# Neighbour maximum: gathers in six pairs, nine ring slots blanked by ScalarE, a tree by threes

## The chip, the cores and the metric

The kernel runs on one core of one Trainium2 chip. The metric is the device time of one launch in microseconds (us): the median of the runs shown. Other engines' names here: PE is TensorE, DVE is VectorE, ACT is ScalarE, POOL is GpSimd, SP is SyncE.

## The reference, cut to what matters

x is 8192 x 128 in float32, adj is a symmetric 8192 x 8192 int32 matrix of 0 and 1 with a full diagonal and about 0.4% ones, so some 33 neighbours in a row. Four layers follow each other, each with a residual sum and a layer norm. The change touches only the first one, the maximum over neighbours; layers 1 to 3 are graph attention layers over the same adj.

```
def _L0_gnn_ref(X, adj):
    neg = jnp.finfo(X.dtype).min
    mask = adj != 0
    def body(_, mrows):
        vals = jnp.max(jnp.where(mrows[:, :, None], X[None, :, :], neg), axis=1)
        has_nbr = jnp.any(mrows, axis=1)
        return (None, jnp.where(has_nbr[:, None], vals, jnp.zeros((), X.dtype)))
    _, out = lax.scan(body, None, mask.reshape(n // CHUNK, CHUNK, n))
    return out.reshape(n, f)

x = _layernorm(x + _L0_gnn_ref(x, adj), axis=-1)
x = _layernorm(x + _L1_gnn_ref(x, W1, a1, adj, 8192), axis=-1)
x = _layernorm(x + _L2_gnn_ref(adj, x, W2, a2), axis=-1)
x = _layernorm(x + _L3_gnn_ref(x, adj, W3, a3), axis=-1)
```

## The kernel before, in words

`neighbour_max` goes through adj in 64 tiles of 128 rows. All five engines run the same sequence of phases, one a tile, and in a phase eight steps, e = 0 to 7. SP loads adj in quarters of 1 MB. The 8192 columns of a row are taken in 64 blocks of 128. Of each block the first neighbour of a row is handled by PE, and what it holds beyond that one is fetched by gathers:

- **The sums.** In step e of a phase PE transposes eight blocks of the tile (L474, `tp`), ACT turns them into 0/1 in fp8 (L430, `stage`), PE marks the first neighbour in each block (L493, `first_ps`), ACT keeps it (L417, `lone`), PE multiplies it with x split in three bf16 parts (six matmuls of 128x512, L507, `sums`), and DVE takes the maximum into `top` (L607, in `pair`). `sums` exists once: PE's `sum_pair` waits for `sums_used`, which DVE's L607 of the step before gives, and L607 waits for `sums_ready`. So the six matmuls and L607 take turns.
- **The gathers.** The neighbours beyond the first of a block are found from codes and counts (PE, L486, `tally`). DVE sorts the codes of the tile in between its L607s (the lines from L686 to L774) and writes up to 24 row numbers to `idx`. POOL then fetches the rows of x with an indirect DMA for each of 24 slots of `ring` (L356, 128 rows x 128 floats a slot). Slots 0 to 11 are always fetched, in the order 6 to 11 and then 0 to 5; slots 12 to 14 always; slots 15-16, 17-18 and 19-23 are three conditional groups (`SIZES` = 12, 3, 2, 2, 5), each fetched only if a row needs it (`need_i`), and otherwise set to -3e38 by a POOL memset (L392). DVE reduces the ring with a tree of maxima: `larger` (L612) and `into` (L619), the latter into `nm` (named X in the profile).

The gathers of tile s are done in POOL's `tile(s)`; DVE reduces them in its phase t = s + 3 (`old` = t - 3), which is also when PE transposes tile t. The waits that link them are `upper_free` and `lower_free` (DVE has read slots 6-11, 0-5), `rest_free` (DVE has read slot 12, at the end of the tree), `gathered` (slots 0-11 have landed), and `rest_ready`, which POOL gives in `report()` once slots 12-23 have landed or are blanked. `follow(part)` makes POOL wait until PE has made `part` of the steps of the phase (`transposed`). In `phase` of DVE, tree operations and sorting operations are interleaved by hand with the calls `step(0)` to `step(7)`, each an L607.

Of the kernel before, what the change touches and what calls it, by code (L numbers as in the profile page):

```python
# [13 lines left out]
ACT = mybir.ActivationFunctionType  # L14
AXX = mybir.AxisListType.X

P = 128
N = 8192
F = 128
T = N // P  # L20
# [5 lines left out]
TOP_BIT = 2.0 ** WORD  # L26
MORE = 8
DEEP = 4
SLOTS = 24
SIZES = (12, 3, 2, 2, 5)  # L30
GROUPS = len(SIZES)
FIRST = [sum(SIZES[:g]) for g in range(GROUPS)]
SURE = 2
HALF = SLOTS // 2
LATER = 2
NEED_AT = 2
SRT = (SLOTS + 7) // 8 * 8
CI = 512
NC = N // CI
# [39 lines left out]
def hold(eng, sem, value):  # L79


    eng.wait_ge(sem, value)
    if not isinstance(value, int):
        eng.sem_inc(SPARE[0], 1)
# [96 lines left out]
def neighbour_max(nc, x, adj, mask_t, x_ext, nm, deg, consts, constants):  # L181
# [14 lines left out]
    with ExitStack() as ctx:  # L196
# [36 lines left out]
        turned_ps = tp[1][:, :, :].rearrange("p a b -> p (a b)").bitcast(F32)  # L233
        need_ps = tp[1][0:1, 0, 0:8].bitcast(F32)
        high = keys[:, 0:NW]
        low_half = adjb[:, :, :].bitcast(BF16).rearrange("p h (n two) -> p h n two", two=2)[:, :, :, 0]

        constants_on_pool, constants_on_vector, again = constants(merged)
# [32 lines left out]
        lower_free = sem("lower_free")  # L271
        rest_free = sem("rest_free")
        gathered = sem("gathered")
        blanked = sem("blanked")
        rest_ready = sem("rest_ready")
        missed_ready = sem("missed_ready")
# [52 lines left out]
        @block.gpsimd  # L329
        def _(pool):  # L330

            constants_on_pool(pool)
            pool.wait_ge(adj_in[PIECES - 1], 16)
            blocks = lambda ap: ap.rearrange("(a two p) f -> a two p f", two=2, p=P)
            for odd in range(2):
                pool.dma_start(blocks(x_ext[0:N, :])[:, 1 - odd], blocks(x)[:, odd]).then_inc(x_copied, 16)
            pool.wait_ge(low_ready, 1)
            pool.dma_start(x_ext[N:N + P, :], top[:, 0, 0:F]).then_inc(low_in, 16)
            sel_steps = Steps(pool, sel_made)
            sel_steps.do(nc.gpsimd.memset(sel[:, :, :], 0.0))  # L340
            for k in range(3):
                rows = range(3 * k, (3, 6, 7)[k])
                for at in range(0, P, 32):
                    for r in rows:
                        sel_steps.do(nc.gpsimd.affine_select(out=sel[:, k, :], in_=sel[:, k, :], compare_op=ALU.not_equal, fill=1.0, base=-(at + r), pattern=[[0, 1]], channel_multiplier=1))
            pool.wait_ge(x_copied, 32)
            pool.wait_ge(low_in, 16)
            blanks = Tally(pool, blanked, 1)
            extra = Tally(pool, low_in, 16)
            pool.sem_inc(blanked, 1)  # L350
            for free in (upper_free, lower_free, rest_free):
                pool.sem_inc(free, 1)

            def gather(k, first, number, done):
                for s in range(first, first + number):
                    pool.indirect_dma_start(ring[:, s, :], None, x_ext,  # L356
                                            bass.IndirectOffsetOnAxis(ap=idx[:, k, s:s + 1], axis=0)).then_inc(done, 16)

            def report():

                extra.wait(0)
                blanks.wait(0)
                pool.sem_inc(rest_ready, 1)

            def tile(t, k, paced=True):

                def follow(part):
                    if paced:
                        hold(pool, transposed, t * 8 + LATER * 8 + part)

                hold(pool, idx_ready, t + 1)
                hold(pool, upper_free, t + 1)
                for part in range(2):
                    follow(part)
                    gather(k, HALF // 2 + 3 * part, 3, gathered)
                report()
                hold(pool, lower_free, t + 1)
                for part in range(3):
                    follow(2 + part)
                    gather(k, 2 * part, 2, gathered)  # L380
                hold(pool, rest_free, t + 1)
                gather(k, FIRST[1], SIZES[1], low_in)
                pool.reg_add(extra.reg, extra.reg, 16 * SIZES[1])
                hold(pool, need_in, t + 1)
                for g in range(SURE, GROUPS):
                    rows = pool.value_load(need_i[0:1, k, g - SURE:g - SURE + 1], min_val=0, max_val=P)
                    with pool.If(rows != 0):
                        gather(k, FIRST[g], SIZES[g], low_in)
                        pool.reg_add(extra.reg, extra.reg, 16 * SIZES[g])
                    with pool.If(rows == 0):  # L390

                        nc.gpsimd.memset(ring[:, FIRST[g]:FIRST[g] + SIZES[g], :], -BIG).then_inc(blanked, 1)  # L392
                        pool.reg_add(blanks.reg, blanks.reg, 1)

            with pool.Fori(0, T // 2 - 1) as it:
                tile(it * 2, 0)
                tile(it * 2 + 1, 1)
            tile(T - 2, 0, False)
            tile(T - 1, 1, False)
            report()  # L400
            pool.wait_ge(x_back, 16)
            for quad in range(NC - 1):
                at = slice(quad * TC, (quad + 1) * TC)
                pool.wait_ge(rows_step, quad + 1)
                nc.gpsimd.tensor_tensor(out=nm[:, at, :], in0=nm[:, at, :], in1=x_again[:, at, :], op=ALU.add).then_inc(x_added, 1)
            pool.wait_ge(missed_ready, 1)
            nc.gpsimd.partition_all_reduce(missed_all[:, :], missed[:, :], P, bass.bass_isa.ReduceOp.max).then_inc(missed_shared, 1)

        @block.scalar
        def _(act):  # L410
# [3 lines left out]
            def lone_pair(p, b):  # L414

                hold(act, first_made, p + 1)
                nc.scalar.activation(lone[:, b, :, :], first_ps[:, :, :], ACT.Relu, saturate=False).then_inc(lone_made, 1)  # L417

            def phase(t, q, k, turn=True, needs=True, pairs=None, quad=None):

                if 1 <= t <= T:
                    act.wait_ge(counted, t)
                    nc.scalar.activation(opens[:, :, 1:WPG], before, ACT.Relu, bias=top_bit[:, 0:1], scale=-TOP_BIT).then_inc(opens_made, 1)
                for e in range(8):
                    if turn:
                        if k == 0 and e == 0:
                            if quad > 0:
                                act.wait_ge(stage_out[q], quad * STORES * 16)
                        hold(act, transposed, t * 8 + e + 1)
                        nc.scalar.activation(stage[:, q, e * TRB:(e + 1) * TRB, k * P:(k + 1) * P],  # L430
                                             tp[e % 2][:, :, :].bitcast(U16), ACT.Sign, saturate=False).then_inc(evacuated, 1)
                    if e == NEED_AT and needs:
                        hold(act, need_summed, t - 1)
                        nc.scalar.activation(need_i[0:1, k % 2, :], need_ps, ACT.Copy).then_inc(need_in, 1)
                    if pairs is not None and e + 1 in pairs[1]:
                        lone_pair(pairs[0] + e + 1, (e + 1) % 2)
                    if e in STORE_AT and t >= TC:
                        store(t // TC - 1, k * len(STORE_AT) + STORE_AT.index(e))

            def store(quad, piece):  # L440

# [129 lines left out]
        def _(dve):  # L571
# [87 lines left out]
            def phase(t, k, extracts=True, finishes=True, quad=None, tops=True):  # L659
# [63 lines left out]
                    steps.did(nc.vector.tensor_scalar(many_no[:, :], bits(y), NW - 1, None, ALU.bitwise_and))  # L723
                if finishes:
                    hold(dve, rest_ready, old + 2)
                    tree.did(larger(h, h, h + h // 2, h // 2))
                if extracts:
                    steps.settle()
                    steps.did(nc.vector.tensor_tensor(out=bits(y), in0=bits(y), in1=many_no[:, :], op=ALU.bitwise_xor))
                if finishes:  # L730
                    tree.did(larger(h, h, h + h // 4, h // 4))
                for d in range(DEEP - 1):
                    if extracts:
                        steps.settle()
                        steps.did(nc.vector.tensor_tensor(out=bits(many_high[:, d, :]), in0=bits(y), in1=exponents[:, 0:1].to_broadcast([P, MORE]), op=ALU.bitwise_and))
                    if d == 0:
                        step(4)
                    if finishes and d == 1:
                        tree.did(larger(h, h, h + 1, 1))
                    if finishes and d == 2:  # L740
                        tree.did(larger(h, h, h + 2, 1))
                    if extracts:
                        steps.settle()
                        if d + 1 < DEEP - 1:
                            steps.did(nc.vector.tensor_tensor(out=y, in0=y, in1=many_high[:, d, :], op=ALU.subtract))
# [1246 lines left out]
```

## Time and profile before

| what | value |
|---|---|
| median of the timed runs | 4901.41 us (4897.9 to 4901.55, 3 runs) |
| span of the profiled execution (the only time given of it) | 5439.8 us |
| neighbour maximum in the profile, first tiles to the last transpose | about 0 to 2137 us |
| layers 1 to 3 in the profile | about 2400 to 5440 us |
| mean granted TensorE clock | 0.929 of full speed |

The profiled execution took 538 us longer than the median of the timed runs. Each time in the rows below is of the profiled execution. A row of a timeline gives the start, the duration, the engine, the line, the operation, and in brackets how long the engine had been idle before it and what ended that.

### The profile page before, as it was taken

Reading aid. Unit: us, or ns where it says so; the run is one execution under the profiler, and the core shown is the slowest. Engines: PE = TensorE matmul, PEld = TensorE weight load, DVE = VectorE, ACT = ScalarE, POOL = GpSimd, SP = SyncE. Lnnn points to the kernel's source line nnn. Section 1 sums busy time; section 2 is a strip of 40 time slices with the busy share of each in tenths; the row PEclk is TensorE's granted clock in tenths of the full one; section 3 lists DMA queues with packets and bytes.
Section 4 is the critical chain, followed back from the end, with each engine's and each line's share of the span. In section 5 each row is a group of like instructions: output and inputs, shape, how many; then the busy total and the mean of one; then the engine's idle time right before and its main releaser. Section 6 shows DMA issues by size and latency. Waiting matters only on the chain. (4 is left out here: it accounts for less than half of the span.)

```text
span 5439.8 us, 68010 instructions
## 1 busy us (share of the span) xinstructions
PE 4559.6 (84%) x22263; PEld 2172.7 (40%) x22263; DVE 4311.2 (79%) x7371; ACT 2207.6 (41%) x2430; POOL 1205.9 (22%) x1342
## 2 busy tenths in 40 slices
PE   4766776677667766579999999999999999999999
PEld 3333333333333333323443333454444445444444
DVE  6666676667666667788888888889999987999998
ACT  3444444444444444398888888410000001000000
POOL 5555445454444455200000000000000000000000
PEclk6888888888888889889999999999999999999999
DMA  7555555555555555233232332122222202212220
GB/s 272 195 187 184 192 197 185 187 182 194 186 179 188 193 169 166 95 130 122 105 126 111 113 127 105 64 102 83 75 84 79 81 9 99 102 70 98 76 96 14
DMA packets 181695, 709.72 MB, mean 130 GB/s; under 512 B 31168, under 2 KB 39872, under 8 KB 132224
## 3 DMA queue, kind: packets, MB, share of 16 engines
q1 hardware_dynamic: 110816, 566.01, 29.3%
q0 software_dynamic: 33760, 73.21, 4.2%
q10 hardware_dynamic: 36864, 67.13, 3.5%
q8 instruction: 157, 2.57, 0.2%
q14 instruction: 98, 0.80, 0.0%
HBM read 630.59 MB, written 79.82 MB: 131 GB/s over the span
## 5 line engine op out<-in xcount | busy, mean ns | idle before, releaser
L1750 PE MATMUL bank<-w,GX 128*128 128x512 f32 x4096 | 1768.4, 593 | 4.8 <-DVE w L1865 4.8
L1865 DVE SCALAR_TENSOR_TENSOR w<-q,E,m 128x512 f32<-128x512 f32 x2048 | 1472.1, 758 | 130.8 <-PE bank L1750 39.1
L356 POOL DMA_INDIRECT ring<-x_ext,idx x1051 | 1032.8, 983 | 1074.2 <-DVE X L619 316.8
L1750 PEld LDWEIGHTS bank<-w,GX 128*128 128x128 f32 x4096 | 777.7, 191 | 975.3 <-issue 975.2
L607 DVE TENSOR_TENSOR top<-top,sums 128x1024 f32<-128x1024 f32 x484 | 589.2, 1217 | 626.7 <-remote 364.8
L507 PE MATMUL sums<-lone,xs 128*128 128x512 fp8e4 x3000 | 838.3, 421 | 287.0 <-DVE top L607 214.9
L1200 PE MATMUL acc<-w,GX 128*128 128x512 f32 x2048 | 939.6, 605 | 65.8 <-DVE w L1458 62.6
L430 ACT ACTIVATE stage<-tp 128x1024 fp8e4<-128x1024 uint16 x512 | 523.7, 1025 | 1088.1 <-remote 598.3
L1458 DVE SCALAR_TENSOR_TENSOR w<-q,E,u 128x1024 f32<-128x1024 f32 x512 | 634.7, 1274 | 1.9 <-PE acc L1200 1.8
L507 PEld LDWEIGHTS sums<-lone,xs 128*128 128x128 bf16 x3000 | 291.5, 105 | 814.7 <-issue 607.4
L1200 PEld LDWEIGHTS acc<-w,GX 128*128 128x128 f32 x2048 | 371.9, 190 | 564.5 <-issue 413.5
L417 ACT ACTIVATE lone<-first_ps 128x1024 fp8e4<-128x1024 f32 x512 | 522.3, 1020 | 83.1 <-PE first_ps L493 39.3
L1231 ACT ACTIVATE above<-q,nd 128x1024 fp8e4<-128x1024 f32 x488 | 516.7, 1142 | 0.0
L1242 ACT ACTIVATE u<-ell,ndd 128x1024 fp8e4<-128x1024 f32 x448 | 478.1, 1141 | 43.7 <-DVE w L1458 43.4
L493 PE MATMUL first_ps<-stage,firsts 128*128 128x512 fp8e4 x1022 | 343.7, 421 | 144.4 <-ACT lone L417 125.2
L474 PE MATMUL tp<-ident_b,adjb 128*128 128x128 bf16 x4096 | 361.8, 237 | 121.0 <-issue 54.6
L1762 ACT ACTIVATE num<-bank 128x512 f32<-128x512 f32 x32 | 19.1, 597 | 1006.4 <-PE bank L1750 1006.4
L1715 POOL TENSOR_TENSOR lone_part<-mean_w,nohas 128x512 f32<-128x512 f32 x32 | 37.7, 1180 | 1583.8 <-DVEq L1823 1561.1
L474 PEld LDWEIGHTS tp<-ident_b,adjb 128*128 128x128 bf16 x4096 | 276.5, 106 | 163.2 <-issue 71.2
L486 PE MATMUL tally<-powers,stage 128*128 128x16 bf16 x4096 | 169.9, 171 | 143.1 <-ACT stage L430 99.4
L486 PEld LDWEIGHTS tally<-powers,stage 128*128 128x128 fp8e4 x4096 | 163.9, 99 | 255.4 <-ACT stage L430 124.5
L612 DVE TENSOR_TENSOR ring<-ring 128x128 f32<-128x128 f32 (+2 forms) x448 | 251.2, 561 | 6.2 <-DMA ring<-x_ext,idx 3.6
(250 smaller groups left out, 2919.3 us busy)
## 6 DMA issues: line engine op xcount, KB each, us to landing
adjb<-in_adj SPq DMA_DIRECT2D x256, 1024.0 KB
m<-mask_t SPq DMA_DIRECT2D x128, 1024.0 KB, 4.8
mask_t<-stage ACTq DMA_DIRECT2D x256, 256.0 KB
den_m<-mask_t SPq DMA_DIRECT2D x64, 1024.0 KB, 6.9
keep_m<-mask_t SPq DMA_DIRECT2D x64, 1024.0 KB, 4.9
ring<-x_ext,idx POOLq DMA_INDIRECT x1051
z<-row_scores SPq DMA_DIRECT2D x30, 256.0 KB, 4.6
xt_rows<-XT SPq DMA_DIRECT2D x8, 512.0 KB, 4.7
```

The lines of the kernel that those rows point to most:

```text
L356: pool.indirect_dma_start(ring[:, s, :], None, x_ext, bass.IndirectOffsetOnAxis(ap=idx[:, k, s:s + 1], axis=0)).then_inc(done, 16)
L417: nc.scalar.activation(lone[:, b, :, :], first_ps[:, :, :], ACT.Relu, saturate=False).then_inc(lone_made, 1)
L430: nc.scalar.activation(stage[:, q, e * TRB:(e + 1) * TRB, k * P:(k + 1) * P], tp[e % 2][:, :, :].bitcast(U16), ACT.Sign, saturate=False).t ...
L474: last = nc.tensor.transpose(tp[e % 2][:, i, :], low_half[:, j // PW, j % PW:j % PW + P], ident_b[:, :])
L507: last = nc.tensor.matmul(out[:, a, :], xs[:, part_, 2 * n + a, :], lone[:, b, a, :], start=(part_ == 0), stop=(part_ == 2))
L607: nc.vector.tensor_tensor(out=top[:, :, :], in0=top[:, :, :], in1=sums, op=ALU.max).then_inc(sums_used, 1)
L1200: last = nc.tensor.matmul(acc[:, h, :], GX[:, j, :], w[:, n % WR1, h, :], start=(j == 0), stop=(j == T - 1))
L1231: nc.scalar.activation(above[:, n % AS, :, i, :], qb[:, c % 2, :, :], ACT.Sign, bias=nd[:, j:j + 1], scale=-1.0, saturate=False).then_inc( ...
L1242: nc.scalar.activation(u[:, n % US, :, i, :], ell[:, c % 2, :, :], ACT.Sign, bias=ndd[:, j:j + 1], saturate=False).then_inc(keeps_made, 1)
L1458: nc.vector.scalar_tensor_tensor(out=w[:, n % WR1, :, :], in0=qb[:, c % 2, :, :], scalar=E[:, j:j + 1], in1=u[:, n // GT % US, :, j % GT, ...
L1750: last = nc.tensor.matmul(acc[b][:, :], GX[:, j, :], w[:, j % WR, :], start=(j == 0), stop=(j == T - 1))
L1865: nc.vector.scalar_tensor_tensor(out=w[:, j % WR, :], in0=q, scalar=E[:, j:j + 1], in1=m[:, b, j, :], op0=ALU.max, op1=ALU.mult).then_inc( ...
```

## The change

Four edits, all in `neighbour_max`. (1) POOL gathers slots 6-11 in three pairs and not in two threes, and the `follow` waits of all gathers come later: the six pairs wait for 1 to 6 steps of PE (before: 0, 1 for the threes and 2, 3, 4 for the pairs), the three gathers of slots 12-14 for 7 steps, the conditional ones for 8. `report()` stands behind the second pair and not behind the sixth gather. (2) POOL no longer blanks; ACT blanks slots 15 to 23 in one operation for each tile at e = 6, before POOL's conditional gathers, which wait for it. (3) ACT may do so when DVE has read the nine slots, for which there is a new semaphore, `spare_read`. (4) The tree over slots 12-23 first takes three times three slots (384 elements each) and not six and three (768 and 384).

```diff
+BLANK_AT = 6
+SPARES = SLOTS - FIRST[SURE]
...
+        spare_slots = ring[:, FIRST[SURE]:SLOTS, :].rearrange("p s f -> p (s f)")
...
             def report():
                 extra.wait(0)
-                blanks.wait(0)
                 pool.sem_inc(rest_ready, 1)
...
-                for part in range(2):
-                    follow(part)
-                    gather(k, HALF // 2 + 3 * part, 3, gathered)
-                report()
+                for part in range(3):
+                    follow(1 + part)
+                    gather(k, HALF // 2 + 2 * part, 2, gathered)
+                    if part == 1:
+                        report()
                 hold(pool, lower_free, t + 1)
                 for part in range(3):
-                    follow(2 + part)
+                    follow(4 + part)
                     gather(k, 2 * part, 2, gathered)
                 hold(pool, rest_free, t + 1)
+                follow(7)
                 gather(k, FIRST[1], SIZES[1], low_in)
                 pool.reg_add(extra.reg, extra.reg, 16 * SIZES[1])
                 hold(pool, need_in, t + 1)
+                follow(8)
+                hold(pool, blanked, t + 1)
                 for g in range(SURE, GROUPS):
...
-                    with pool.If(rows == 0):
-                        nc.gpsimd.memset(ring[:, FIRST[g]:FIRST[g] + SIZES[g], :], -BIG).then_inc(blanked, 1)
-                        pool.reg_add(blanks.reg, blanks.reg, 1)
...
+                    if e == BLANK_AT and 2 <= t < T + 2:
+                        blank(t - 2)
...
+            def blank(tile):
+                if tile > 0:
+                    act.wait_ge(spare_read, tile)
+                nc.scalar.activation(spare_slots, top_bit[:, 0:1].to_broadcast([P, SPARES * F]), ACT.Copy, scale=-BIG / TOP_BIT).then_inc(blanked, 1)
...
                 if finishes:
                     hold(dve, rest_ready, old + 2)
-                    tree.did(larger(h, h, h + h // 2, h // 2))
+                    tree.did(larger(h, h, h + 3, 3))
...
                 if finishes:
-                    tree.did(larger(h, h, h + h // 4, h // 4))
+                    tree.did(larger(h, h, h + 6, 3))
                 for d in range(DEEP - 1):
...
                     if d == 0:
                         step(4)
+                    if finishes and d == 0:
+                        larger(h, h, h + 9, 3).then_inc(spare_read, 1)
                     if finishes and d == 1:
+                        hold(dve, spare_read, old + 1)
                         tree.did(larger(h, h, h + 1, 1))
```

On DVE, between the maxima of step 3 and step 5 of a phase in the steady state. Before (L607 is the maximum of a step, L612 the tree, L723 to L755 the sort):

```order
425 L607 TENSOR_TENSOR top<-top,sums 128x1024
426 L723 TENSOR_SCALAR many_no<-many 128x8
427 L612 TENSOR_TENSOR ring<-ring 128x768
428 L729 TENSOR_TENSOR many<-many,many_no 128x8
429 L612 TENSOR_TENSOR ring<-ring 128x384
430 L735 TENSOR_TENSOR many_high<-many,exponents 128x8
431 L607 TENSOR_TENSOR top<-top,sums 128x1024
432 L745 TENSOR_TENSOR many<-many,many_high 128x8
433 L735 TENSOR_TENSOR many_high<-many,exponents 128x8
434 L612 TENSOR_TENSOR ring<-ring 128x128
```

The same place of the changed kernel, where L616 is the maximum of a step and L621 the tree:

```order
432 L616 TENSOR_TENSOR top<-top,sums 128x1024
433 L732 TENSOR_SCALAR many_no<-many 128x8
434 L621 TENSOR_TENSOR ring<-ring 128x384
435 L738 TENSOR_TENSOR many<-many,many_no 128x8
436 L621 TENSOR_TENSOR ring<-ring 128x384
437 L744 TENSOR_TENSOR many_high<-many,exponents 128x8
438 L616 TENSOR_TENSOR top<-top,sums 128x1024
439 L621 TENSOR_TENSOR ring<-ring 128x384
440 L757 TENSOR_TENSOR many<-many,many_high 128x8
441 L744 TENSOR_TENSOR many_high<-many,exponents 128x8
442 L621 TENSOR_TENSOR ring<-ring 128x128
```

The first operation of the tree is half as long, and a third one of 384 elements stands behind the maximum of step 4. On ACT, around step 6 of a phase, in the changed kernel (L431 is `stage`, L418 `lone`; before, the same rows without the row of `ring`):

```order
106 L431 ACTIVATE stage<-tp 128x8x128 [waits transposed]
107 L418 ACTIVATE lone<-first_ps 128x1024 [waits first_made]
108 L447 ACTIVATE ring<-top_bit 128x1152 [waits spare_read]
109 L431 ACTIVATE stage<-tp 128x8x128 [waits transposed]
110 L418 ACTIVATE lone<-first_ps 128x1024 [waits first_made]
```

One operation of 1152 elements comes between the `lone` of step 7 and the `stage` of step 7.

## Rows read from the trace of the kernel before

**Rows 1.** The page: span of the profiled execution.

```profile
span 5439.8 us, 68010 instructions
```

**Rows 2.** Busy time by stretch: length, then each engine, PEclk, DMA share, GB/s.

```profile
100.00:2137.00 2037.00, 1428.59 (x11608) 734.82 (x11606) 1385.77 (x2897) 958.91 (x1079) 1016.11 (x1128) 0.87 0.55 185
2137.00:2400.00 263.00, 165.44 (x985) 80.83 (x983) 198.22 (x434) 135.63 (x147) 60.44 (x63) 0.81 0.34 119
2400.00:5440.00 3040.00, 2927.27 (x9156) 1324.63 (x9154) 2656.21 (x3905) 1077.17 (x1167) 72.78 (x69) 0.99 0.25 89
```

**Rows 3.** Groups of instructions, 100 to 2137 us: busy, mean ns | idle before, ended by.

```profile
L507 PE MATMUL sums<-lone,xs 128*128 128x512 fp8e4 x2874 | 806.2, 422 | 267.3 <-DVE top L607 209.1 <-issue 54.9
L760 DVE MATCH_REPLACE8 keys<-srt,keys 128x536 f32<-128x536 f32 x119 | 83.4, 700 | 0.0
```

**Rows 4.** Timeline of an undisturbed stretch, from the maximum of step 3 on.

```profile
999.99 1.22 DVE L607 TENSOR_TENSOR top<-top,sums 128x1024 f32<-128x1024 f32 x1 [1.09 <-PE sums L507]
...
1001.20 0.95 DVE L612 TENSOR_TENSOR ring<-ring 128x768 f32<-128x768 f32 x1
1001.35 1.45 PE L507 MATMUL sums<-lone,xs 128*128 128x512 fp8e4 x6 [0.25 <-DVE top L607]
...
1002.18 0.56 DVE L612 TENSOR_TENSOR ring<-ring 128x384 f32<-128x384 f32 x1
1002.66 0.16 DVE L735 TENSOR_TENSOR many_high<-many,exponents 128x8 int32<-128x8 int32 x1
1002.84 1.22 DVE L607 TENSOR_TENSOR top<-top,sums 128x1024 f32<-128x1024 f32 x1
...
1003.98 0.16 DVE L745 TENSOR_TENSOR many<-many,many_high 128x8 f32<-128x8 f32 x1
...
1006.28 1.20 DVE L607 TENSOR_TENSOR top<-top,sums 128x1024 f32<-128x1024 f32 x1
...
1007.63 1.46 PE L507 MATMUL sums<-lone,xs 128*128 128x512 fp8e4 x6 [0.89 <-DVE top L607]
...
1009.12 1.22 DVE L607 TENSOR_TENSOR top<-top,sums 128x1024 f32<-128x1024 f32 x1 [0.20 <-issue]
...
1011.98 1.22 DVE L607 TENSOR_TENSOR top<-top,sums 128x1024 f32<-128x1024 f32 x1 [0.20 <-PE sums L507]
...
1015.42 1.21 DVE L607 TENSOR_TENSOR top<-top,sums 128x1024 f32<-128x1024 f32 x1
...
1018.27 1.22 DVE L607 TENSOR_TENSOR top<-top,sums 128x1024 f32<-128x1024 f32 x1 [0.71 <-PE sums L507]
...
1021.37 1.21 DVE L607 TENSOR_TENSOR top<-top,sums 128x1024 f32<-128x1024 f32 x1
```

**Rows 5.** The same timeline: ACT and POOL around step 7.

```profile
1009.13 0.61 PE L474 MATMUL tp<-ident_b,adjb 128*128 128x128 bf16 x8
...
1009.67 1.15 POOL L392 MEMSET ring<- 128x256 f32 x3
...
1010.33 0.70 DVE L760 MATCH_REPLACE8 keys<-srt,keys 128x536 f32<-128x536 f32 x1
...
1010.59 1.02 ACT L430 ACTIVATE stage<-tp 128x1024 fp8e4<-128x1024 uint16 x1 [2.30 <-PE tp L474]
...
1015.61 0.95 POOL L356 DMA_INDIRECT ring<-x_ext,idx  x1 [4.79 <-PE tp L474]
```

**Rows 6.** The same timeline a few steps on: a stall of all engines.

```profile
1027.40 0.95 POOL L356 DMA_INDIRECT ring<-x_ext,idx  x1 [0.31 <-issue]
...
1029.96 1.02 ACT L430 ACTIVATE stage<-tp 128x1024 fp8e4<-128x1024 uint16 x1 [9.28 <-remote]
...
1030.08 1.22 DVE L607 TENSOR_TENSOR top<-top,sums 128x1024 f32<-128x1024 f32 x1 [5.70 <-remote]
```

**Rows 7.** The page's costliest groups: layers 1 to 3 on PE, and an ACT copy.

```profile
L1750 PE MATMUL bank<-w,GX 128*128 128x512 f32 x4096 | 1768.4, 593 | 4.8 <-DVE w L1865 4.8
L1762 ACT ACTIVATE num<-bank 128x512 f32<-128x512 f32 x32 | 19.1, 597 | 1006.4 <-PE bank L1750 1006.4
```

More of the change, by code:

```diff
@@ L273, in neighbour_max @@
         gathered = sem("gathered")
+        spare_read = sem("spare_read")
         blanked = sem("blanked")
@@ L347, in _ @@
             pool.wait_ge(low_in, 16)
-            blanks = Tally(pool, blanked, 1)
             extra = Tally(pool, low_in, 16)
-            pool.sem_inc(blanked, 1)
             for free in (upper_free, lower_free, rest_free):
```

## The prediction

> **What bounds the kernel now.** I read the busy time by stretch first. From 2400 us to the end PE is busy 2927.3 of 3040 us at a granted clock of 0.99 (the higher level, 2.4 GHz) [rows 2], and the largest group there, 4096 matmuls, costs 0.43 us each with 4.8 us of waiting in all [rows 7]. These layers are PE's; nothing in the change reaches them. The stretch from 100 to 2137 us is the neighbour maximum, and there no engine is busy more than 1428.6 of 2037 us [rows 2].
>
> So I read there what a step waits for. The timeline shows two engines that take turns: PE's six matmuls start at 1001.35, 0.14 us after DVE's L607 (999.99 + 1.22) has ended; they take 1.45 us, and the next L607 starts at 1002.84 [rows 4]. That is a period of 2.85 us, and it cannot be less while `sums` exists once: 1.22 + 0.14 + 1.45 + 0.04. It is more where DVE has more than about 1.63 us of other work between two L607s. L607 of step 4 ends at 1004.06, and that of step 5 starts at 1006.28 with no idle time before it: 2.22 us of sorting and tree, a period of 3.44 us, and PE's next matmuls start 0.89 us late, released by that L607 [rows 4]. The starts of L607 give a whole tile: 2.85 (step 4), 3.44, 2.84, 2.86, 3.44, 2.85, 3.10 (step 2) [rows 4]. Step 3 is disturbed in this tile; I estimate it like step 2, at 3.10, since it too has about three half-microsecond operations. Sum: 24.5 us a tile.
>
> The profile shows more than that. 2874 matmuls of L507 are 479 steps, 59.9 tiles [rows 3], in 2037 us: 34.0 us a tile, 9.5 more than 24.5. The rest are stalls of all engines at once, such as ACT's 9.28 and DVE's 5.70 us, which end together at 1030 us although PE's work that they wait for is long done, and which fall into a row of gathers by POOL [rows 6]. Over 60 tiles they make some 570 us. The profiled execution took 5439.8 us [rows 1], 538 more than the median of 4901.4. Layers 1 to 3 can't have given that back (PE's idle time in them is 113 us in all), so nearly all of the stalls must be absent from the timed runs: 4901.4 - 3040 - 263 - 100 = 1498 us for the same 60 tiles, 25.0 each. At most about 0.5 us of stall a tile is left, launch and end included. I therefore price the change in the undisturbed tile of 24.5 us and add it to the timed median; on the profiled execution it would be 5439.8 plus the same, if its stalls stayed as they are.
>
> **The tree.** Before L607 of step 4 the change takes 768 - 384 elements away: 0.95 - 0.56 = 0.39 us [rows 4]. Does it pay? DVE is through there at 1002.82 (1002.66 + 0.16), PE's matmuls end at 1002.80, and L607 starts at 1002.84 [rows 4]. Both come at once, so without DVE's part PE's is the bound: gain 0.00 to 0.02 us. Behind L607 of step 4 it adds an operation of 384 elements. From such a one to the next independent one is 1002.66 - 1002.18 = 0.48 us [rows 4]. DVE has no slack there (the period of step 5 is 3.44 against 2.85), so L607 of step 5 and all behind it come 0.48 us later. Is this won back later in the tile? No: the following periods are already at 2.84 and 2.86, the turn-taking minimum, with DVE idle for 0.20 us [rows 4]. 64 tiles have a reduction; in phases 4 to 64, which are 61, sums and sorting lie around it. 61 x 0.48 = 29.3 us. In the last two phases no sorting is done and the extra operation hides under PE's matmuls; in phase 3 there is no sum. Bounds: if the 0.39 us came back in full, 0.09 x 61 = 5.5 us; if the chain of three dependent maxima exposes the whole duration, 0.56 x 61 = 34 us. I take 0.48, because the row has the same form and the same neighbours.
>
> **The blanks on ACT.** No row has this operation. 512 elements take 0.597 us in a copy [rows 7] and 1024 take 1.02 [rows 5], so 1152 would be about 1.13 us; bounds 1.02 and 1.3 (twice the step from 1024). It lies between `lone` of step 7 and `stage` of step 7. ACT is idle there for 2.30 us until 1010.59, so it is free from 1008.29; the transposes it waits for end at 1009.74 [rows 5]. The gap is 1.45 us, 1.93 with DVE's delay. Even 1.3 us fits: cost 0. Without the cover, its 1.13 us would go onto `stage`, and from there onto PE's counts of step 7, 61 times: 69 us; only the part beyond 1.45 us would count. Its wait for `spare_read` is met some 3 us earlier, since DVE reads the slots right behind L607 of step 4.
>
> **The blanks off POOL.** 1.15 us of memset go [rows 5]. POOL idles 4.79 us behind them until the first gather at 1015.61 [rows 5], so this saves nothing on the path. The Trainium skill ("SBUF — State Buffer", Who interferes with whom) says that GpSimd and DVE lock each other out of a shared pair of ports when DVE runs in a two-port mode. By that rule up to 1.15 us of DVE's time could be freed in each tile, at most 61 x 1.15 = 70 us faster. The trace doesn't bear it out here: MATCH_REPLACE started at 1010.33, in the middle of the memsets (1009.67 to 1010.82), and took 0.70 us [rows 5], as it does on average over 119 [rows 3].
>
> **The order of the gathers.** In an undisturbed tile POOL starts at 1015.61, when DVE has freed the upper slots [rows 5], and then issues one gather in 1.25 us (0.95 and 0.31 between) [rows 6]: pairs at 1015.6, 18.1, 20.6, 23.1, 25.6, 28.1. The gates open when PE's transposes of step k - 1 are done. They start about with the L607 before (1009.13 against 1009.12) and take 0.61 us [rows 4, 5], so with the periods above the six gates are at 1012.6, 16.0, 18.9, 22.0, 25.1, 27.9: each before its pair, the last by 0.2 us. The twelve gathers stay one unbroken row, cost 0. `report()` comes after four gathers, not six (1020.6, not 1023.1), while DVE needs it after L607 of step 3, at about 1025.7: more room than before. The next three start at about 1031.9 (gate 7) instead of 1030.9, the conditional ones behind gate 8 and the blank at about 1035.6; two of them end at 1038.1. The next tile's first gather is due at 1015.6 + 24.5 + 0.5 = 1040.6. POOL has 2.5 us left, and what waits behind it (DVE's `gathered`, `rest_ready`) is not late.
>
> **Sum.** +29.3 + 0 + 0 + 0 = +29.3 us on 4901.4: about 4930 us. A measurement of this kernel can tell about 0.2% (10 us) from no change.
>
> **The rivals.** (a) *The earlier part comes back.* If in the timed runs DVE and not PE sets L607 of step 4, the 0.39 us return: +5.5 us, 4907, no change that can be told. The row shows a tie, so some tenths are possible: 0.20. (b) *The gates break up the stalls: faster.* The stalls lie in rows of 8 to 10 gathers, and PE can't give its `transposed` in them [rows 6]. With two gathers for each step of PE, POOL would halt sooner when PE is stuck, and PE might go on sooner. In the profile that could be worth several us a tile. In the timed runs some 0.5 us a tile is left, and if half of PE's idle 113 us in the later layers is of the profiler too, 1.4 us. With 0.9 us removed it is (0.48 - 0.9) x 60 = -25: 4876. It decides in favour of faster where more than 0.48 + 0.16 = 0.64 us a tile is removed; against it speaks the count of 25.0 against 24.5. Chance 0.16. (c) *POOL or ACT becomes late.* The margin of 2.5 us is used up by a tile with nineteen gathers, or the blank takes over 1.45 us: another 0.5 us a tile, 4960. Chance 0.06. The forecast itself, 4915 to 4945, has 0.58.
>
> **How the numbers follow.** Slower by over 0.2%: 0.58 and 0.06 less a little, 0.62; within: 0.21; faster: 0.17. The range of 8 in 10 is 4875 to 4950: it takes in (a), the half of (b) that saves least, and the bound of 34 us with some ACT delay, and leaves out the rest of (b) and (c).
>
> **What the profile of the changed kernel would show.** If right: from L607 of step 4 to that of step 5 about 3.92 us instead of 3.44, without idle time before the latter; step 4 still at 2.85; the blank at 1.1 to 1.2 us and `stage` of step 7 still waiting for PE's transposes; POOL's twelve gathers in an unbroken row where nothing stalls. The profiled span may well move otherwise than the timed median, since rival (b) acts on stalls that the profiled execution has and the timed ones hardly do. It would be wrong if the timed runs had stalls after all, if step 4 became shorter, or if ACT's operation were much longer than its neighbours by size.

## The result and the profile after

The changed kernel takes 4929.23 us (4925.68 to 4936.98), the kernel before 4901.48 (4897.9 to 4905.22): a ratio of 1.0055, 95% interval 1.0039 to 1.0072. The forecast was about 4930 us, and slower.

The stretches of the changed kernel (length, then PE, weight loads, DVE, ACT and POOL with their instruction counts, granted clock, DMA share, GB/s) answer to [rows 2]:

```profile
0.00:100.00 100.00, 38.32 (x526) 31.78 (x526) 70.58 (x137) 40.37 (x44) 53.97 (x80) 0.69 0.85 316
100.00:1620.00 1520.00, 1239.36 (x11509) 663.32 (x11510) 1371.77 (x2935) 1014.41 (x1128) 982.78 (x983) 0.99 0.74 247
1620.00:1880.00 260.00, 169.53 (x1066) 84.22 (x1064) 205.57 (x458) 141.70 (x154) 64.78 (x63) 0.81 0.36 124
1880.00:4924.00 3044.00, 2928.80 (x9168) 1323.89 (x9164) 2661.07 (x3908) 1081.06 (x1171) 73.26 (x69) 0.99 0.25 89
```

The later layers stand as before (3044 us here, 3040 in [rows 2]). The neighbour maximum takes 1520 us where the profile before had 2037, so the span is 4924.0 us against 5439.8 while the timed median is 28 us worse. The profile before was of an odd execution: profiled once more, the unchanged kernel has a span of 4901.1 us (run e7 below), and its stretch is

```profile
100.00:1597.00 1497.00, 1237.22 (x11485) 661.40 (x11484) 1369.07 (x2872) 951.67 (x1067) 1033.51 (x1118) 0.99 0.75 251
```

That is the base for the traces that follow: 1520 - 1497 = 23 us in this stretch. The timeline of DVE's and PE's rows around steps 4 and 5, which answers to [rows 4], shows where they went:

```profile
1006.43 0.55 DVE L621 TENSOR_TENSOR ring<-ring 128x384 f32<-128x384 f32 x1
1006.58 1.45 PE L516 MATMUL sums<-lone,xs 128*128 128x512 fp8e4 x6 [0.40 <-DVE top L616]
1007.01 0.56 DVE L621 TENSOR_TENSOR ring<-ring 128x384 f32<-128x384 f32 x1
...
1008.07 1.22 DVE L616 TENSOR_TENSOR top<-top,sums 128x1024 f32<-128x1024 f32 x1 [0.43 <-PE sums L516]
...
1009.21 0.55 DVE L621 TENSOR_TENSOR ring<-ring 128x384 f32<-128x384 f32 x1
1009.44 1.45 PE L516 MATMUL sums<-lone,xs 128*128 128x512 fp8e4 x6 [0.33 <-DVE top L616]
...
1012.00 1.20 DVE L616 TENSOR_TENSOR top<-top,sums 128x1024 f32<-128x1024 f32 x1
...
1013.34 1.46 PE L516 MATMUL sums<-lone,xs 128*128 128x512 fp8e4 x6 [1.37 <-DVE top L616]
1013.40 1.16 ACT L447 ACTIVATE ring<-top_bit 128x1152 f32<-128x1152 f32 x1
...
1014.84 1.22 DVE L616 TENSOR_TENSOR top<-top,sums 128x1024 f32<-128x1024 f32 x1 [0.20 <-PE sums L516]
```

DVE's maximum of step 4 (L616 at 1008.07) now waits 0.43 us for PE: the work saved ahead of it became idle time. The maximum of step 5 follows after 1012.00 - 1008.07 = 3.93 us, before 3.44, with no idle time ahead of it, and PE waits 1.37 us for it instead of 0.89. ACT's blank took 1.16 us.

The longer step is there in every tile of the steady state: counted over the trace it takes 3.93 us in the median and 3.44 in e7, and in every fourth tile 3.97 and 3.44. (Behind every fourth tile the maxima of four tiles in `top` are merged by DVE and turned by PE; this is called the merge below.) That is 30 us in all. The stretch differs by only 23 us mainly because the kernel before loses time in step 0 (3.74 us against 3.50 in the mean of the 45 tiles without a merge), where its memsets are in the way (see e2).

### The profile page after: what moved, and what is told of

Read it like the earlier page. It is cut to its first block and busy times, and to the rows that moved or that the text cites. A ratio compares the mean times of both kernels' runs of the same rounds, so it can differ in the third digit from the quotient of the medians.

```text
span 4924.0 us, 68018 instructions
## 1 busy us (share of the span) xinstructions
PE 4376.0 (89%) x22263; PEld 2103.2 (43%) x22263; DVE 4309.0 (88%) x7435; ACT 2277.5 (46%) x2494; POOL 1174.8 (24%) x1194
## 5 line engine op out<-in xcount | busy, mean ns | idle before, releaser
L358 POOL DMA_INDIRECT ring<-x_ext,idx x1051 | 1064.7, 1013 | 591.4 <-issue 331.2
L516 PE MATMUL sums<-lone,xs 128*128 128x512 fp8e4 x3000 | 738.9, 382 | 268.2 <-DVE top L616 246.6
L431 ACT ACTIVATE stage<-tp 128x1024 fp8e4<-128x1024 uint16 x512 | 522.4, 1022 | 518.6 <-PE tp L483 441.4
L616 DVE TENSOR_TENSOR top<-top,sums 128x1024 f32<-128x1024 f32 x484 | 587.3, 1213 | 123.1 <-PE sums L516 122.6
L516 PEld LDWEIGHTS sums<-lone,xs 128*128 128x128 bf16 x3000 | 261.8, 97 | 744.6 <-issue 491.0
L418 ACT ACTIVATE lone<-first_ps 128x1024 fp8e4<-128x1024 f32 x512 | 520.8, 1017 | 43.4 <-PE first_ps L502 42.3
L483 PE MATMUL tp<-ident_b,adjb 128*128 128x128 bf16 x4096 | 325.3, 225 | 69.4 <-DVE X L639 37.1
L502 PE MATMUL first_ps<-stage,firsts 128*128 128x512 fp8e4 x1022 | 310.5, 386 | 0.0
L483 PEld LDWEIGHTS tp<-ident_b,adjb 128*128 128x128 bf16 x4096 | 252.7, 100 | 100.5 <-DVE X L639 40.4
L621 DVE TENSOR_TENSOR ring<-ring 128x384 f32<-128x384 f32 (+2 forms) x512 | 261.9, 512 | 10.5 <-DMA ring<-x_ext,idx 7.9
L1778 ACT ACTIVATE ex<-ex 128x512 f32<-128x512 f32 x32 | 20.2, 630 | 539.9 <-DVE ex L1836 539.9
```

What stands on the lines that cost most here:

```text
L358: pool.indirect_dma_start(ring[:, s, :], None, x_ext, bass.IndirectOffsetOnAxis(ap=idx[:, k, s:s + 1], axis=0)).then_inc(done, 16)
L483: last = nc.tensor.transpose(tp[e % 2][:, i, :], low_half[:, j // PW, j % PW:j % PW + P], ident_b[:, :])
L516: last = nc.tensor.matmul(out[:, a, :], xs[:, part_, 2 * n + a, :], lone[:, b, a, :], start=(part_ == 0), stop=(part_ == 2))
L616: nc.vector.tensor_tensor(out=top[:, :, :], in0=top[:, :, :], in1=sums, op=ALU.max).then_inc(sums_used, 1)
```

## The experiments

Each kernel ran beside the kernel before on the same chip; ratios are to its runs there.

**e1: the tree alone.** On the kernel before:

```diff
-                    tree.did(larger(h, h, h + h // 2, h // 2))
+                    tree.did(larger(h, h, h + 3, 3))
...
-                    tree.did(larger(h, h, h + h // 4, h // 4))
+                    tree.did(larger(h, h, h + 6, 3))
...
                         step(4)
+                    if finishes and d == 0:
+                        tree.did(larger(h, h, h + 9, 3))
```

> The kernel before with the tree by threes alone; gates, report and POOL's memsets as before. Theory A (PE's six matmuls and DVE's maximum take turns, and the third operation of 384 elements behind the maximum of step 4 lengthens step 5 by its 0.48 us in 61 phases): +29 us, 4930. Theory B (the time is lost by the later gathers or by the blank on ACT): 0, 4901. In the profile A expects 3.9 us from the maximum of step 4 to that of step 5 where nothing stalls; the stalls of all engines should be there as in the kernel before, so a span near 5450 us.

Measured: 4935.53 us, ratio 1.0059 (1.0043 to 1.0075). The tree alone makes the whole loss: 33 us here. Its span is 4934.5 us: with the gates of before, the long stalls are absent, so that part of the expectation was wrong.

**e2: the gates alone.** On the kernel before, the `follow` waits and the place of `report()` of the change; POOL blanks, the tree is old.

> The kernel before with the later gates alone (six pairs behind 1 to 6 steps, the three behind 7, the conditional ones behind 8, report behind the second pair); old tree, POOL blanks. Theory A: 4901 timed, no change, since the gates open before POOL is ready in an undisturbed tile. Theory B (later gathers make DVE wait): +10 to +29. Theory C (the timed runs hold stalls that the gates break up): faster, -10 to -30. For the profile: if the gates are what ended the stalls, the span falls from 5440 to about 4900 us; if the blank off POOL ended them, it stays near 5440.

Measured: 4923.54 us, ratio 1.0038 (1.0027 to 1.0050): 21 us slower. Theory A said that nothing would happen, and the trace has no stalls that the gates could have broken up (theory C; its span is 4923.8 us). The number lies in the range of theory B, but the cause is another than the lateness of the gathers. The timeline of POOL and DVE at the end of a tile of e2 shows what did:

```profile
870.58 0.17 DVE L770 SCALAR_TENSOR_TENSOR pad<-srt,row_no 128x24 f32<-128x24 f32 x1
...
870.67 0.96 DVE L771 TENSOR_SCALAR need<-srt 128x3 bf16<-128x3 f32 x1
870.70 0.90 POOL L395 MEMSET ring<- 128x256 f32 x2
...
871.69 0.18 DVE L777 TENSOR_TENSOR idx<-pad,base 128x24 uint32<-128x24 f32 x1
871.79 0.95 DVE L615 TENSOR_TENSOR ring<-ring 128x768 f32<-128x768 f32 x1
...
873.52 1.21 DVE L610 TENSOR_TENSOR top<-top,sums 128x1024 f32<-128x1024 f32 x1
```

`need`, a TENSOR_SCALAR on three elements, takes 0.96 us and ends as POOL's two memsets do, though its record starts 0.03 us before theirs. In a tile of the same kernel where POOL was gathering at this time, it took 0.23:

```profile
895.71 0.23 DVE L771 TENSOR_SCALAR need<-srt 128x3 bf16<-128x3 f32 x1
...
897.83 1.22 DVE L610 TENSOR_TENSOR top<-top,sums 128x1024 f32<-128x1024 f32 x1
```

All behind it, up to the maximum of step 0 (L610), comes 0.73 us late: 2.85 us from `need` to that maximum instead of 2.12. It is no single case: over the whole trace of e2, 30 of 61 `need` overlap with a memset, all 30 are long and end with it, and none of the other 31 is. The groups of e2 and of e7 (the unchanged kernel) over 100 to 1600 us give the sum: busy, mean ns | idle.

```profile
L771 DVE TENSOR_SCALAR need<-srt 128x3 bf16<-128x3 f32 x58 | 32.1, 554 | 0.0
```

```profile
L768 DVE TENSOR_SCALAR need<-srt 128x3 bf16<-128x3 f32 x59 | 19.1, 324 | 0.0
```

In the changed kernel, where POOL has no memsets in its tiles, it is (over 100 to 1620 us)

```profile
L780 DVE TENSOR_SCALAR need<-srt 128x3 bf16<-128x3 f32 x59 | 10.1, 172 | 0.0
```

(554 - 172) x 58 is 22 us in e2, and (324 - 172) x 59 is 9 us in the kernel before. The latter is partly hidden: in e7 a `need` of 0.58 us, beside the memsets, makes step 0 3.80 us long (from the L607 at 679.19 to that at 682.99) instead of 3.44.

```profile
680.17 0.90 POOL L392 MEMSET ring<- 128x256 f32 x2
680.52 0.58 DVE L768 TENSOR_SCALAR need<-srt 128x3 bf16<-128x3 f32 x1
```

By this sum `need` explains 13 of the 21 us between the kernel before and e2. Whether it is behind all of them, e11 below tells.

**e3: the change with the old tree.** On the changed kernel:

```diff
-                    tree.did(larger(h, h, h + 3, 3))
+                    tree.did(larger(h, h, h + h // 2, h // 2))
...
-                    tree.did(larger(h, h, h + 6, 3))
+                    larger(h, h, h + h // 4, h // 4).then_inc(spare_read, 1)
...
-                    if finishes and d == 0:
-                        larger(h, h, h + 9, 3).then_inc(spare_read, 1)
```

> The changed kernel with the old tree (six and three slots ahead of step 4; the second of them gives spare_read). Theory A: 4901, the whole loss is gone, and 3.44 us from the maximum of step 4 to that of step 5. Theory B: 4930 stays. If gates or blank bring a gain that the tree hid, it shows here as below 4895.

Measured: 4898.69 us, ratio 0.9986 (0.9977 to 0.9995). It ran a second time as a base for later runs:

> The changed kernel with the old tree once more, on the same chip as the next two, as their base: 4895 to 4902.

Measured: 4898.52 us, ratio 0.9994 (0.9985 to 1.0002). The loss is gone. By the medians the rest of the change is worth 3.6 and 4.6 us in its favour, at the limit of what can be told: one of the two intervals takes in 1.

**e4: the third operation ahead of step 4.** On the changed kernel, the same three operations, another place:

```diff
                     tree.did(larger(h, h, h + 6, 3))
+                    larger(h, h, h + 9, 3).then_inc(spare_read, 1)
...
-                    if finishes and d == 0:
-                        larger(h, h, h + 9, 3).then_inc(spare_read, 1)
```

> The changed kernel with the third operation by threes ahead of the maximum of step 4 instead of behind it: the same three operations, another place. Theory A: DVE's work ahead of step 4 is then 3 x 384 elements instead of 768 and 384, about 0.1 us over the bound: +3 to +9 us, 4904 to 4910. Rival A' (it is the number of operations and waits that costs, wherever they stand): 4930.

Measured: 4901.71 us, ratio 0.9997 (0.9987 to 1.0008), 3 us over e3 on the same chip, the low end of the 3 to 9 us that were expected, and within the scatter. What costs is not the number of operations, but on which side of an L616 they stand. The timeline of DVE in e4:

```profile
987.64 1.20 DVE L616 TENSOR_TENSOR top<-top,sums 128x1024 f32<-128x1024 f32 x1
...
989.41 1.15 DVE L621 TENSOR_TENSOR ring<-ring 128x384 f32<-128x384 f32 x2
990.48 0.16 DVE L745 TENSOR_TENSOR many_high<-many,exponents 128x8 int32<-128x8 int32 x1
990.55 1.21 DVE L616 TENSOR_TENSOR top<-top,sums 128x1024 f32<-128x1024 f32 x1
...
993.99 1.20 DVE L616 TENSOR_TENSOR top<-top,sums 128x1024 f32<-128x1024 f32 x1
```

Step 4 takes 2.91 us (990.55 - 987.64) instead of 2.85, step 5 is back at 3.44.

**e8: the change with the old gates.** The `follow` waits and `report()` of before; tree and blank of the change.

> The changed kernel with the gates and the report of before (blank on ACT and tree by threes stay). The later gates cost 21 us with POOL's memsets in them. Theory L (the memsets then fall beside DVE's TENSOR_SCALAR of need, which can't run at the same time): without memsets the gates cost nothing, so 4929, like the changed kernel. Theory G (the later gathers themselves cost): 4929 - 21 = 4908.

Measured: 4928.76 us, ratio 1.0049 (1.0036 to 1.0063), as the changed kernel. Theory G is out. Without memsets the gates cost nothing that can be told, so the 21 us of e2 need both the later gates and the memsets.

**e11: need made from two tensors.** On e2:

```diff
-                    nc.vector.tensor_scalar(need[...], srt[...], 1.0, None, ALU.is_ge).then_inc(need_made, 1)
+                    nc.vector.tensor_tensor(out=need[...], in0=srt[...], in1=ones[:, 0:1].to_broadcast([P, GROUPS - SURE]), op=ALU.is_ge).then_inc(need_made, 1)
```

> The kernel with the gates alone (4923.5), and need made by a TENSOR_TENSOR with a column of ones as second input instead of a TENSOR_SCALAR with a constant; POOL's memsets stay where they are. Theory L2 (a memset shuts out only an operation of DVE that reads one tensor through both ports): need runs at 0.17 us beside the memset, and the time falls to about 4902. Theory L1 (a memset shuts out any small operation of DVE that comes in it): need stays at 0.96 us in the same tiles, 4923.

Measured: 4900.8 us, ratio 0.9994 (0.9985 to 1.0003): all of the 21 us are back, and only the form of `need` was changed. The group over 100 to 1600 us:

```profile
L771 DVE TENSOR_TENSOR need<-srt,ones 128x3 bf16<-128x3 f32 x59 | 9.2, 157 | 0.0
```

The memsets lie where they did (29 of the 61 `need` overlap with one, in the whole trace), and this form isn't held up by them. The Trainium skill ("SBUF — State Buffer", Who interferes with whom) says that a GpSimd operation and a DVE operation in a two-port mode shut each other out, and that one with two SBUF inputs is concerned only where GpSimd reads SBUF. e2 and e11 agree with both halves, as far as `need` ran in such a mode, which no trace shows.

**e9: the blank twice.** On the changed kernel:

```diff
+                nc.scalar.activation(spare_slots, top_bit[:, 0:1].to_broadcast([P, SPARES * F]), ACT.Copy, scale=-BIG / TOP_BIT).then_inc(blanked_once, 1)
+                act.wait_ge(blanked_once, tile + 1)
                 nc.scalar.activation(spare_slots, ...).then_inc(blanked, 1)
```

> The changed kernel, with ACT's blank of nine slots done twice, one behind the other (2.3 us in all and a wait between). The prediction's step says that what is beyond the gap of 1.93 us counts: about 0.5 us in 61 phases, +30 us, 4960. By the trace of the changed kernel ACT's stage of step 7 has about another 0.9 us before PE's counts need it: then +0 to +10, up to 4939.

Measured: 4930.36 us, ratio 1.0055 (1.0041 to 1.0069): the same as the changed kernel, and 1.6 us over e8, which ran on the same chip. The timeline of ACT, and PE's counts:

```profile
1018.91 1.16 ACT L448 ACTIVATE ring<-top_bit 128x1152 f32<-128x1152 f32 x1
...
1020.10 1.16 ACT L450 ACTIVATE ring<-top_bit 128x1152 f32<-128x1152 f32 x1
...
1021.17 1.00 ACT L432 ACTIVATE stage<-tp 128x1024 fp8e4<-128x1024 uint16 x1
...
1023.01 0.55 PE L498 MATMUL tally<-powers,stage 128*128 128x16 bf16 x16
```

`stage` follows the second blank without idle time, so it is late, and still done (1022.17) 0.8 us before the counts that need it. The blank had over a microsecond more of cover than the prediction gave it.

**e7: the kernel before, profiled again.**

> The kernel before, unchanged, profiled once more. If its profiled execution of 5439.8 us was an odd one, this span is near 4900 us and shows no stalls of all engines; if profiling brings the stalls to this order of gathers each time, it is near 5440. The kernel with the tree alone had the same gathers and a span of 4934.5, so I expect near 4900. Its needs of DVE should show some memset collisions, about 6 us in all.

Measured: 4902.78 us, span 4901.1 us, no stall of all engines. The stalls of [rows 6] don't come with that order of gathers each time.

**e5 and e10: using the slack.** On e3, DVE's two operations on `cnt` (`junk` and `deg`) go behind `step(0)`; e10 also moves the last maximum of the ring:

```diff
-                if finishes:
-                    tree.settle()
-                    hold(dve, lower_free, old + 2)
-                    into(old, None, h).then_inc(rest_free, 1)
...
                 step(5)
+                if finishes:
+                    tree.settle()
+                    hold(dve, lower_free, old + 2)
+                    into(old, None, h).then_inc(rest_free, 1)
```

> The changed kernel with the old tree, and two small operations on the counts (0.13 us each from start to start) moved from ahead of the maximum of step 0 to behind it, where DVE has 0.71 us of idle time. By the taking of turns: step 0 is 0.26 us shorter, step 1 unchanged, 61 times: -16 us against the old tree, about 4883. If the sum of DVE's work is what counts: 0.

Measured: 4884.73 us, ratio 0.9962 (0.9949 to 0.9974), 14 us under e3 on the same chip.

> The same, and the last maximum of the ring (into X) moved from ahead of the maximum of step 5 to behind it, where DVE has 0.20 us of idle time. Step 5 is 0.21 us shorter, step 6 the same: another -13 us, about 4870, 0.6% below the kernel before. Rival: rest_free comes 1.4 us later, POOL's last gathers are late, and it gives back the 13 us or more.

Measured: 4863.91 us (4857.5 to 4883.47), ratio 0.9931 (0.9914 to 0.9948), 39 us under the kernel before on the same chip, 21 under e5, and the fastest here. The same place in e5, where the last maximum of the ring (X) is still ahead of the maximum of step 5:

```profile
1013.46 0.28 DVE L621 TENSOR_TENSOR ring<-ring 128x128 f32<-128x128 f32 x1
1013.88 0.29 DVE L628 TENSOR_TENSOR X<-X,ring 128x128 f32<-128x128 f32 x1
1014.08 0.18 DVE L763 TENSOR_TENSOR keys<-many_high,many_no 128x24 int32<-128x24 int32 x1
```

The timeline of e10:

```profile
998.28 1.22 DVE L616 TENSOR_TENSOR top<-top,sums 128x1024 f32<-128x1024 f32 x1
...
1000.18 0.28 DVE L621 TENSOR_TENSOR ring<-ring 128x128 f32<-128x128 f32 x1
1000.38 0.18 DVE L759 TENSOR_TENSOR keys<-many_high,many_no 128x24 int32<-128x24 int32 x1
...
1001.29 1.20 DVE L616 TENSOR_TENSOR top<-top,sums 128x1024 f32<-128x1024 f32 x1
...
1002.41 0.29 DVE L628 TENSOR_TENSOR X<-X,ring 128x128 f32<-128x128 f32 x1
...
1003.64 0.94 POOL L358 DMA_INDIRECT ring<-x_ext,idx  x1 [1.50 <-DVE X L628]
...
1004.14 1.22 DVE L616 TENSOR_TENSOR top<-top,sums 128x1024 f32<-128x1024 f32 x1
```

Step 5 falls to 3.01 us and step 6 stays at 2.85. The gain of step 5 is 0.43 us and not 0.21, since the moved operation had also waited about 0.2 us for the tree's result in its old place: from L621 to the operation on `keys` it is 0.62 us in e5 and 0.20 in e10. POOL's gathers do start late behind it here (1.50 us of idle time). 0.43 us in some 60 tiles would be 26 us, and 21 were measured, so a little may have been given back; no run tells by what.

## Why the prediction was right, step by step

- **The tree, +29.3 us: right, place and size.** The changed kernel is 4929.2 us and e3, with the old tree, 4898.7 (in another set of runs): 30.5 us; e1 shows the tree alone, e4 that the place decides. By the trace it is 3.93 - 3.44 = 0.49 us in each of 61 phases, 29.9 us. The 0.39 us ahead of step 4 return nothing: they stand as idle time before L616, which is 0.43 us in the row shown. Rival (a) is out.
- **The blank on ACT, 0: right in sum, wrong in its rule.** "Only the part beyond 1.45 us would count" failed: e9 used 2.3 us at no cost that can be told. The step took the time at which `stage` *can* start for the time at which it is *needed*; the gap runs on to PE's counts. (Its upper bound of 1.3 us for the blank is also more than its own rule gives: twice the step from 1024 elements is 1.23. The blank took 1.16.)
- **The blanks off POOL, 0: wrong in the mechanism, small in size.** The step that failed is "the trace doesn't bear it out here". It tested the rule on MATCH_REPLACE, which isn't held up (0.70 us beside memsets and without them), and not on the TENSOR_SCALAR that follows some 3 us later, which is. In the tile that it read, that TENSOR_SCALAR met no memset. The memsets cost the kernel before some microseconds (e3 is 3 to 5 us faster); with the later gates they cost some 21 (e2 against e11), and the change is spared these only because it takes the memsets away with the same edit.
- **The gates, 0: right for the change** (e8), and for the reason given in three tiles of four: they open before POOL is ready. Moving the gates without the blank would have cost 21 us, which the prediction, pricing the edits one by one, did not see. Nor did it see that in the fourth tile, where the merge delays PE, the gates do hold POOL up. That costs nothing that can be told (e8, without these waits, is no faster). In such a tile of the changed kernel:

```profile
926.00 0.94 POOL L358 DMA_INDIRECT ring<-x_ext,idx  x1 [1.59 <-PE tp L483]
...
929.26 1.26 POOL L358 DMA_INDIRECT ring<-x_ext,idx  x1 [1.07 <-PE tp L483]
```

- **The stalls.** That the timed runs hold next to none was right: the second profile has none and a span of 4901.1 us. What the 25.0 us a tile leave over the 24.5 is not stall either. An undisturbed tile takes 24.3 us there (the median; step 3 is 2.94 us, not the 3.10 that was estimated). In the mean of 59 tiles, three of four take 24.7 us and the fourth, with the merge, 27.2: 25.3 on average. The prediction had no merge in its tile. Rival (b) had nothing to act on. The guess that the gates might move the profiled span through the stalls is not borne out: e1 and e7, with the old gates, have none either. Why the first profiled execution had them stays open: of thirteen profiled executions it was the only one.
- **Sum.** Tree +30.5, the rest -3.6 to -4.6: about +26 to +27, measured 27.8. The agreement with 29.3 to within 2 us is partly luck: the small gain that the prediction missed is of the size of the scatter.

## What to carry to other kernels

Where two engines take turns on one buffer, as PE and DVE do here on `sums`, count each engine's other work turn by turn and not in sum: work taken from a turn with slack is worth nothing, the same work put into a full turn costs all of itself, and moving an operation from a full turn to one with slack is worth all that it took in the full one, its waits included (0.43 us for an operation of 0.21 in e10). When two kinds of operation are said to exclude each other, look through several tiles for an instruction of exactly that kind beside the other before ruling it out. And when a profile's own time is a tenth off the timed runs, price the change in its undisturbed stretches.

## What the hardware showed that was not expected

- Memsets of POOL stretch a TENSOR_SCALAR of DVE on three elements from 0.17 to 0.96 us (e2), and not a TENSOR_TENSOR in its place (0.157 us in the mean, e11).
- In the changed kernel, where four tiles are merged, PE waits for DVE, and the granted clock falls behind that wait. The stretches from before the merge to behind it:

```profile
1018.00:1020.40 2.40, 2.27 (x19) 1.14 (x16) 2.40 (x9) 2.32 (x3) 0.00 (x0) 1.00 0.94 385
1020.40:1023.60 3.20, 0.55 (x5) 0.32 (x4) 3.20 (x7) 0.14 (x1) 1.36 (x2) 0.99 0.08 28
1023.60:1027.50 3.90, 3.90 (x18) 2.03 (x19) 0.83 (x3) 1.94 (x2) 2.29 (x3) 0.57 0.51 121
```

PE was busy 0.55 of 3.20 us. In the next 3.9 us the mean granted clock was 0.57, near the lower level of 1.2 GHz, and the six matmuls took 2.29 us instead of 1.46:

```profile
1023.60 1.03 PE L483 MATMUL tp<-ident_b,adjb 128*128 128x128 bf16 x8 [2.65 <-DVE X L639]
...
1025.28 2.29 PE L516 MATMUL sums<-lone,xs 128*128 128x512 fp8e4 x6
```
